# Front part of a Mamba block with a looked-up feed-forward: first indices ahead of the gate input, table, diagonals, 1 + e and the mask at other places

**Profiler page.** One profiled execution on the slowest core, in us unless ns is written; L12 is line 12 of the kernel. 1 busy time (PEld: TensorE's weight loads), 2 busy tenths in 40 slices (PEclk: granted clock), 3 DMA queues, 4 the chain that ended last, 5 costly groups with the idle time before them and its releaser, 6 DMA issues.

```text
span 260.4 us, 3284 instructions; the slowest of 8 cores (255.7 to 260.4 us)
## 1 busy us (share of the span) xinstructions
PE 216.1 (83%) x1077; PEld 115.4 (44%) x1077; DVE 235.3 (90%) x438; ACT 188.5 (72%) x301; POOL 119.6 (46%) x68
## 2 busy tenths in 40 slices
PE   7995896289898798879887986898805899999995
PEld 2441243035343343334343444443405688778771
DVE  0698899999999999999999999999999899999912
ACT  1228899646988868986788686999993599887210
POOL 0200640545627753884487358744711056445430
PEclk9999779559999999999999999899975699999999
DMA  6484276204638766779776559895100000000002
GB/s 128 110 247 128 65 226 163 81 0 78 211 116 236 184 131 194 176 167 220 188 199 156 133 133 255 176 168 110 46 0 0 4 1 3 0 0 3 0 0 81
DMA packets 13120, 29.39 MB, mean 113 GB/s; under 512 B 4368, under 2 KB 4752, under 8 KB 13104
## 3 DMA queue, kind: packets, MB, share of 16 engines
q1 hardware_dynamic: 8160, 21.40, 28.5%
q0 software_dynamic: 2016, 7.60, 15.8%
q10 hardware_dynamic: 2928, 0.19, 1.0%
HBM read 22.60 MB, written 0.56 MB: 89 GB/s over the span
## 4 chain that ended last, share of the span: by engine, by line
DVE 54%; PE 28%; issue 7%; DMA 7%; ACT 2%; SPq 1%; POOL 0%; DVEq 0%
DVE plane L617 23%; DVE h L704 21%; PE bank L952 15%; PE bank L847 5%; PE bank L961 5%; DMA idx_in<-in_idx_gu 4%; DMA win_sb<-in_win_t 3%; ACT idx_s L400 1%; PE bank L874 1%; DVE delta L671 1%; DVE pair L751 1%; DVE h L697 1%; DVE delta L675 1%; DVE du L682 1%; PE bank L917 1%
## 5 line engine op out<-in xcount | busy, mean ns | idle before, releaser
L847 PE MATMUL bank<-plane,table 128*128 128x512 f16 (+1 forms) x432 | 106.9, 391 | 0.2 <-DVE plane L617 0.2
L314 POOL TENSOR_TENSOR h<-du,b_rows 128x2048 f32<-128x2048 f32 x15 | 67.8, 4519 | 58.8 <-DVE plane L617 45.9
L617 DVE TENSOR_SCALAR plane<-idx_s 128x1024 f16<-128x1024 int16 (+1 forms) x216 | 74.6, 420 | 2.5 <-ACT idx_s L400 2.5
L704 DVE TENSOR_TENSOR_SCAN h<-bank,h 128x512 f32<-128x512 f32 x64 | 73.0, 1202 | 0.0
L847 PEld LDWEIGHTS bank<-plane,table 128*128 128x128 f16 x432 | 42.3, 100 | 58.8 <-DVE plane L617 21.6
L409 ACT ACTIVATE bank<-delta,neg_a 128x512 f32<-128x512 f32 x64 | 41.8, 688 | 8.7 <-DVE h L704 8.7
L917 PE MATMUL bank<-consts,h 128*128 128x128 f32 x128 | 25.8, 302 | 25.1 <-DVE h L704 24.8
L952 PE MATMUL bank<-xt_hi,w_gu 128*128 128x256 f16 (+1 forms) x176 | 40.2, 279 | 1.4 <-DVE xt_lo L816 1.4
L952 PE MATMUL bank<-xt_lo,w_gu 128*128 128x256 f16 (+1 forms) x176 | 40.2, 278 | 0.0
L388 ACT CAST w_gu<-bank 128x512 f16<-128x512 f32 (+1 forms) x44 | 24.5, 581 | 13.5 <-PE bank L847 13.2
L400 ACT ACTIVATE idx_s<-idx_in,consts 128x1024 int16<-128x1024 int32 (+1 forms) x27 | 30.9, 1143 | 3.4 <-DMA idx_in<-in_idx_gu 1.9
(11 more groups left out here) (110 smaller groups left out, 207.0 us busy)
## 6 DMA issues: line engine op xcount, KB each, us to landing
idx_in<-in_idx_gu SPq DMA_DIRECT2D x20, 512.0 KB, 4.2
b_rows<-b_scratch SPq DMA_DIRECT2D x8, 512.0 KB, 5.4
acc_d<-y_part POOLq DMA_DIRECT2D x7, 512.0 KB, 7.1
z_t<-y_part POOLq DMA_DIRECT2D x6, 512.0 KB, 6.4
idx_in<-in_idx_dn SPq DMA_DIRECT2D x10, 256.0 KB, 6.2
xg_sb<-in_x_gate SPq DMA_DIRECT2D x1, 1024.0 KB, 9.0
idx_d<-in_idx_dn POOLq DMA_DIRECT2D x1, 768.0 KB, 9.9
idx_in<-in_idx_gu SPq DMA_DIRECT2D x2, 384.0 KB, 3.3
```

The costliest lines, as they stand in the source:

```text
L314: pool.tensor_tensor(h[:, n % HSLOTS], du[:], b_rows[:, g % 2, n % GRP:n % GRP + 1, :].to_broadcast([P, ET, L]), ALU.mult).then_inc(S["db_ ...
L617: dve.tensor_scalar(plane[:, s % 2, q, 0:w], idx_s[:, s % 2, 0:w], float(q), None, ALU.is_equal).then_inc(S["planes_ready"], 1)
L704: dve.tensor_tensor_scan(h[:, n % HSLOTS, et, :], decay_bank(n, et)[:], h[:, n % HSLOTS, et, :], 0.0, ALU.mult, ALU.add).then_inc(S["scan_ ...
L847: m = pe.matmul(bank[DEC_BANK[k % 3]][:, 0:w], table[:, q, :], plane[:, s % 2, q, c:c + w], start=(q == 0), stop=(q == PLANES - 1))
```

**Old kernel.**

| what | us |
| --- | --- |
| median of the timed runs | 261.86 |
| profiled execution, its own time | 262.19 |
| its span on the slowest core (core 1) | 260.4 |
| VectorE busy in the span | 235.3 (90%) |
| TensorE, ScalarE, GpSimd busy | 216.1, 188.5, 119.6 |
| xpad of the first VectorE tile there, conv on VectorE starts | 11.74 |
| last conv matmul on TensorE ends | 19.98 |
| first index tile landed (issued at 9.81, behind the gate input) | 19.96 |
| last `u` tile ready; projection of its last two tiles on TensorE | 24.55; 24.59 to 27.82 |
| first softplus instruction of ScalarE, last one ends | 29.64; 39.08 |
| VectorE: first rounding instruction | 32.61 |
| VectorE: first state's product, 2.29 us long, starts | 45.80 |
| VectorE: product of the gate (1.20 us long) starts, behind the first state's scans | 52.60 |
| VectorE: first scan of the third state starts | 66.69 |

**Computes.**

```python
def mamba(hidden, z, in_proj_w, conv_w, conv_b, x_proj_w, dt_proj_w, dt_proj_b, A_log, D):
    x = einsum('ed,bld->bel', in_proj_w, hidden)             # 512 channels, 512 positions
    u = silu(causal_depthwise_conv(x, conv_w) + conv_b)      # 4 taps
    x_dbl = einsum('ke,bel->bkl', x_proj_w, u)               # 16 + 16 + 16 rows
    dt_lo, Bm, Cm = x_dbl[:, :16], x_dbl[:, 16:32], x_dbl[:, 32:]
    delta = softplus(einsum('er,brl->bel', dt_proj_w, dt_lo) + dt_proj_b)
    A = -exp(A_log)
    # over the positions l, for 16 states n:
    #   state = state * exp(delta_l * A) + delta_l * u_l * B_l ;  y_l = sum_n state * C_l
    y = (y + D * u) * silu(z)
    return swapaxes(y, 1, 2)

def ffn(x, lut, gate_idx, up_idx, down_idx):                 # lut of 16 numbers, 1376 x 512 indices
    h = silu(x @ lut[gate_idx].T) * (x @ lut[up_idx].T)
    return h @ lut[down_idx].T

x = x + mamba(ctx, layernorm(x))                             # z = layernorm(x)
x = x + ffn(layernorm(x))
```

**Change tried.** The load of the first index tile is issued ahead of that of the gate input. VectorE builds the decoding table before the convolution, and splits the first planes around the last `u` tile. GpSimd instead of ScalarE builds the four diagonals with D. The 1 + e of the softplus is made by ScalarE instead of VectorE. The mask for the positions before the sequence is put on the first half of `xdbl` in two copies of ScalarE, instead of on `du`, so that `du` is one instruction for each tile instead of two. ScalarE makes exp(A_log) behind the softplus, the first three decays ahead of the copies of step 0, and the copies of the skip term and of step 1 and the cast of step 3 behind the first state's last decay. Its table load and the tanh of the gate come after the next state's first three decays, and VectorE's product of the gate stands behind the planes of the first state.

```diff
@@ -101,8 +101,8 @@
         neg_a = sb("neg_a", [P, ET, DS])
         cw = sb("cw", [P, ET, KC])
         vec = sb("vec", [P, 3, ET])
-        halves = sb("halves", [P, 2 * ET + 1])
-        cb_half, d_half, keep_half = halves[:, 0:ET], halves[:, ET:2 * ET], halves[:, 2 * ET:2 * ET + 1]
+        halves = sb("halves", [P, 2 * ET])
+        cb_half, d_half = halves[:, 0:ET], halves[:, ET:2 * ET]
         consts = sb("consts", [P, 2 * P + 2])
         ident, stripe = consts[:, 0:P], consts[:, P:2 * P]
         below, keep = consts[:, 2 * P:2 * P + 1], consts[:, 2 * P + 1:2 * P + 2]
@@ -241,12 +241,12 @@
             sp.dma_start(xproj_sb[:], xproj_t.rearrange("(t p) k -> p t k", p=P)).then_inc(S["proj_loaded"], 16)
             sp.dma_start(dt_sb[:], dt_t).then_inc(S["proj_loaded"], 16)
             sp.wait_ge(in_loaded[KM - 1], 32)
+            load_idx(0)
             sp.dma_start(xg_sb[:], x_gate.rearrange("(s p) h -> p s h", p=P)).then_inc(S["xg_loaded"], 16)
-            load_idx(0)
             load_idx(1)
             load_idx(2)
 
-            sp.wait_ge(S["xdbl_copied"], 1)
+            sp.wait_ge(S["xdbl_copied"], 2)
             sp.dma_start(b_d, xdbl[DR:DR + DS, :]).then_inc(S["b_stored"], 16)
             sp.wait_ge(S["b_stored"], 16)
 
@@ -279,14 +279,17 @@
             pool.memset(half[:], -0.5).then_inc(S["half_ready"], 1)
             for et in range(ET):
                 pool.memset(xpad[:, et, 0:KC - 1], 0.0).then_inc(S["pad_zero"], 1)
-            pool.wait_ge(S["consts_loaded"], 16)
-            pool.tensor_scalar(keep_half, keep, 0.5, 1.0, ALU.mult, ALU.mult).then_inc(S["halves_ready"], 1)
             pool.wait_ge(S["cb_loaded"], 16)
             pool.tensor_scalar(cb_half, vec[:, 0, :], 0.5, 1.0, ALU.mult, ALU.mult).then_inc(S["halves_ready"], 1)
             pool.wait_ge(S["proj_loaded"], 32)
             pool.tensor_scalar(xproj_sb[:], xproj_sb[:], 0.5, 1.0, ALU.mult, ALU.mult).then_inc(S["proj_half"], 1)
             pool.wait_ge(S["vec_loaded"], 48)
             pool.tensor_scalar(d_half, vec[:, 2, :], 0.5, 1.0, ALU.mult, ALU.mult).then_inc(S["halves_ready"], 1)
+            pool.wait_ge(S["consts_loaded"], 16)
+            pool.wait_ge(S["halves_ready"], 2)
+            for et in range(ET):
+                pool.tensor_scalar(d_diag[:, et, :], ident, d_half[:, et:et + 1], 1.0, ALU.mult, ALU.mult)\
+                    .then_inc(S["skip_diag"], 1)
 
 
             pool.wait_ge(S["zstat"], ST + 3)
@@ -337,6 +340,7 @@
                 pool.wait_ge(S["y_even"], 16 * (DS // 2 - 1))
                 pool.tensor_tensor(acc_d[:], acc_d[:], z_t[:], ALU.add).then_inc(S["merged"], 1)
 
+            pool.wait_ge(S["zn_ready"], ST)
             for n in range(1, DS):
                 if n == DS - 1:
                     add(n - 2)
@@ -430,7 +434,7 @@
                 act.wait_ge(S["xp_ready"], i + 1)
                 act.copy(xpad[:, et, KC - 1:], bank[3 + et][:]).then_inc(S["xpad_ready"], 1)
             act.wait_ge(S["consts_loaded"], 16)
-            act.wait_ge(S["halves_ready"], 2)
+            act.wait_ge(S["halves_ready"], 1)
 
             for i, et in enumerate(U_ORDER):
                 if et < CONV_PE:
@@ -442,20 +446,15 @@
                 else:
                     act.wait_ge(conv_step[et - CONV_PE], KC)
                     act.activation(v_tanh[:, et, :], delta[:, et, :], ACT.Tanh, scale=0.5).then_inc(S["vh_ready"], 1)
-                if i == 1:
+                if i == 0:
                     cast(0)
-                    act.wait_ge(S["vec_loaded"], 48)
-                    act.activation(neg_a[:], neg_a[:], ACT.Exp).then_inc(S["setup_act"], 1)
-                    act.wait_ge(S["setup_act"], 1)
-                    act.mul(neg_a[:], neg_a[:], -1.0).then_inc(S["setup_act"], 1)
             act.preload_act_table_set("natural_log_exp_and_others")
-            act.wait_ge(S["halves_ready"], 3)
-            for et in range(ET):
-                act.mul(d_diag[:, et, :], ident, d_half[:, et:et + 1]).then_inc(S["skip_diag"], 1)
             act.wait_ge(S["xdbl_ready"], 1)
-            act.copy(xdbl[:], bank[6][0:NX, :]).then_inc(S["xdbl_copied"], 1)
+            act.mul(xdbl[:, 0:OWN], bank[6][0:NX, 0:OWN], keep[0:NX, :]).then_inc(S["xdbl_copied"], 1)
+            act.copy(xdbl[:, OWN:], bank[6][0:NX, OWN:]).then_inc(S["xdbl_copied"], 1)
             cast(1)
 
+            act.wait_ge(S["vec_loaded"], 48)
             for et in range(ET):
                 act.wait_ge(S["dt_ready"], et + 1)
                 act.wait_ge(S["u_ready"], U_ORDER.index(et) + 1)
@@ -466,28 +465,28 @@
                 act.wait_ge(S["abs_ready"], et + 1)
                 act.activation(v_half[:, et, :], v_half[:, et, :], ACT.Exp, scale=-1.0).then_inc(S["exp_ready"], 1)
                 act.wait_ge(S["exp_ready"], et + 1)
+                act.activation(v_tanh[:, et, :], v_half[:, et, :], ACT.Identity, bias=1.0).then_inc(S["w_ready"], 1)
                 act.activation(du[:, et, :], v_half[:, et, :], ACT.Ln, bias=1.0).then_inc(S["ln_ready"], 1)
+            act.activation(neg_a[:], neg_a[:], ACT.Exp).then_inc(S["setup_act"], 1)
+            act.wait_ge(S["setup_act"], 1)
+            act.mul(neg_a[:], neg_a[:], -1.0).then_inc(S["setup_act"], 1)
             act.wait_ge(S["ctt_ready"], 1)
             act.copy(ct[:], bank[6][:, 0:TT * NX].rearrange("p (t k) -> p t k", k=NX)[:, :, DR + DS:NX])\
                 .then_inc(S["ct_ready"], 1)
-            copy_units(0)
-            cast(2)
             act.wait_ge(S["ct_ready"], 1)
             for r in range(DEC_RING):
                 decay(r)
-            for tt in range(TT):
-                act.wait_ge(S["ud_ready"], tt + 1)
-                act.copy(acc_d[:, tt, :], bank[TURN_BANK[tt]][:]).then_inc(S["ud_copied"], 1)
-            copy_units(1)
-            cast(3)
-            act.preload_act_table_set("exp_and_others")
-
+            copy_units(0)
+            cast(2)
             for n in range(DS):
                 for r in range(n * ET + DEC_RING, (n + 1) * ET):
                     decay(r)
                 if n == 0:
-                    act.wait_ge(S["zn_ready"], ST)
-                    act.activation(z_tanh, zn, ACT.Tanh).then_inc(S["ztanh_ready"], 1)
+                    for tt in range(TT):
+                        act.wait_ge(S["ud_ready"], tt + 1)
+                        act.copy(acc_d[:, tt, :], bank[TURN_BANK[tt]][:]).then_inc(S["ud_copied"], 1)
+                    copy_units(1)
+                    cast(3)
                 if n == 1:
                     for tt in range(TT):
                         act.wait_ge(S["gzt_ready"], tt + 1)
@@ -500,6 +499,10 @@
                 if n + 1 < DS:
                     for r in range((n + 1) * ET, (n + 1) * ET + DEC_RING):
                         decay(r)
+                    if n == 0:
+                        act.preload_act_table_set("exp_and_others")
+                        act.wait_ge(S["zn_ready"], ST)
+                        act.activation(z_tanh, zn, ACT.Tanh).then_inc(S["ztanh_ready"], 1)
                     weigh(n)
                     for s in range(SCAN_STEPS[n], SCAN_STEPS[n] + early(n)):
                         copy_units(s)
@@ -608,12 +611,18 @@
             dve.wait_ge(step, 11)
             dve.tensor_tensor(lut_parts[:, :, 1], lut_half, lut_parts[:, :, 0], ALU.subtract).then_inc(step, 1)
 
-            def planes(s):
+            dve.wait_ge(step, 12)
+            dve.tensor_tensor(table[:].rearrange("p q (two c) -> p (q two) c", two=2),
+                              stripe[:, 0:HALF].unsqueeze(1).broadcast_to([P, 2 * PLANES, HALF]),
+                              lut_parts[:].rearrange("p q two -> p (q two)").unsqueeze(2)
+                              .broadcast_to([P, 2 * PLANES, HALF]), ALU.mult).then_inc(S["table_ready"], 1)
+
+            def planes(s, first=0, last=PLANES):
                 w = width(s)
                 dve.wait_ge(S["idx_cast"], s + 1)
                 if s >= 2:
                     dve.wait_ge(S["unit_ready"], unit_no(s - 1))
-                for q in range(PLANES):
+                for q in range(first, last):
                     dve.tensor_scalar(plane[:, s % 2, q, 0:w], idx_s[:, s % 2, 0:w], float(q), None,
                                       ALU.is_equal).then_inc(S["planes_ready"], 1)
 
@@ -636,14 +645,10 @@
                                              delta[:, et, :], ALU.mult, ALU.add).then_inc(conv_step[et - CONV_PE], 1)
             take(0)
             take(1)
-            dve.wait_ge(step, 12)
-            dve.tensor_tensor(table[:].rearrange("p q (two c) -> p (q two) c", two=2),
-                              stripe[:, 0:HALF].unsqueeze(1).broadcast_to([P, 2 * PLANES, HALF]),
-                              lut_parts[:].rearrange("p q two -> p (q two)").unsqueeze(2)
-                              .broadcast_to([P, 2 * PLANES, HALF]), ALU.mult).then_inc(S["table_ready"], 1)
-            planes(0)
             take(2)
+            planes(0, 0, 3)
```

(18 more changed lines are left out.)

**Estimate beforehand.** One serial chain where the change acts, then VectorE (235.3 of 260.4 us busy): 3.7 us gained by the first scan, 1.5 left at the second state, about 1.9 from the third to the end; 260.0 us, range 258.6 to 261.3.

**After the run.** Run time went up by 0.58%.

The changed kernel takes 263.63 us (median of four runs, 263.53 to 263.67) against 262.12 us (261.73 to 262.47) for the kernel before in the same session: ratio 1.0058, 95% interval 1.004 to 1.0075. It is slower by 1.5 us, where about 2 us less was forecast. A few executions of these kernels are 1 to 5% longer, nearly all of them at a lower granted clock on some of the cores; the ratios leave them out, and without them the medians of the kernel before beside the experiments are 261.33 and 261.31 us instead of the 261.43 and 261.68 us of all its executions.

What follows compares the result with a forecast made beforehand.

Steps and rivals of the forecast that it cites:

- Front part: Up to the first scan: du ready near 42, first scan near 44.4 instead of 48.12, 3.7 us gained.
- ScalarE's row behind the first scan: From first scan to tanh: ScalarE ends near 53.7, VectorE ends planes near 51.7 and stands still for 2 us.
- Gate product: Behind the first state's planes: VectorE takes 1.2 us, second state's scans start near 54.9 instead of 56.40.
- the sum: Up to the second state: 3.7 us gained, part lost, 1.5 us left; about 1.9 us lasting to the end.
- way to the other side: Before the second state: late ScalarE work and lower clock push the wait to 5 us, ending at 262.6 us; slower 0.04.
- From there the order is the old one: From the third state's start, near 64.8 instead of 66.69: old order, about 1.9 us lasting to the end.

**Why the prediction was wrong.**

**Main cause.** The order of the work behind the first state's scans was changed so that VectorE's gate product fell together with GpSimd's product for the third state. The two instructions, both with two operands in SBUF, exclude each other: GpSimd's, 4.52 us long, had started 1.83 us before, and VectorE's took 3.76 us instead of 1.20. With GpSimd held until the gate product was done, and nothing else changed, it took 1.23 us and the kernel 261.15 us, ratio to the kernel before 0.9989 (0.9962 to 1.0016) instead of 1.0058. Another 2.0 us are VectorE's wait for ScalarE's later tanh. With only ScalarE's and VectorE's new orders behind the first state's scans put into the kernel before, the kernel took 265.92 us, ratio 1.0157.

The Trainium skill, "SBUF — State Buffer", section "Who interferes with whom", states that "A DVE instruction with two SBUF inputs contends with a GpSimd instruction that reads SBUF", and its section "SBUF: two separate sides" that whichever of the two starts first has the shared ports for its whole instruction. For this pair the traces agree in both directions: VectorE second, 1.20 to 3.76 us, ending 1.07 us after GpSimd; VectorE first by 0.16 us, 1.22 us, and GpSimd 5.45 instead of 4.52 us.

**Point by point.**

- Front part: the first scan near 44.4 was forecast and came at 44.27 on the slowest core of the profile; this step held. But its gain was counted from 48.12, the slowest core of one execution. Over the eight cores the median moved from 45.9 to 44.1, 1.8 us, and the kernel with the changed front and the old orders behind it took 260.75 us, ratio 0.9951 (0.9917 to 0.9985), 1.3 us less: the 3.7 us counted on for this part were too many for a launch. A small slip in it: the last `u` tile was ready at 25.28 before; 24.55 is the end of the one ahead of it.
- ScalarE's row behind the first scan: its end was forecast near 53.7 and measured at 53.41, and VectorE's wait for the tanh, forecast as 2 us, was 1.91. Held. It costs 2.0 us of distance between the two states' first scans (10.31 us with GpSimd held, 8.32 with ScalarE's old order).
- Gate product: "then takes 1.2 us for the gate product" is the first step that failed. It took 3.76 us, 2.56 us more. The 1.20 us had been read at a place where GpSimd's product was just ending (0.09 us of overlap), while at the new place its next one has just begun: in both kernels it is let go by the end of the very planes behind which the gate product now stands. No term of the sum and no way to the other side had this meeting in it. So the second state's scans came at 57.13 instead of the forecast 54.9, and 0.73 us later than before, not 1.5 us earlier.
- Without this meeting the forecast still fails. With GpSimd held the front's 1.8 us and the 2.0 us lost by the late tanh cancel: the second state's first scan came at 54.2 in the median of the cores, as before, and the kernel was no faster (ratio 0.9989). The second term that was mis-sized is therefore the front's gain, 3.7 us in the sum and 1.8 us over the cores.
- "From there the order is the old one": nearly. TensorE stood still longer around the gate product and on the slowest core its granted clock was 0.68 of full speed from 64 to 70 us instead of 1.00; decoded units came late, and one decay held a scan by 0.81 us. With GpSimd held the clock in that stretch was 0.94 to 1.00 over the cores and no scan waited for a decay on any of them. This term was not in the sum.
- The way to the other side was named as late ScalarE work and a lower clock pushing the wait to 5 us. The loss of distance was 4.6 us (12.87 against 8.28), near that size, but more than half of it, 2.56 us, stood as no wait in the rows: it was a longer instruction.

**The sum as measured.** For the slowest cores: 3.85 us earlier at the first scan (48.12 to 44.27), 4.58 us lost up to the second state, 0.46 us more up to the last scan (183.91 to 185.10, a difference of 1.19), and 0.3 us behind it, within what cores of one kernel differ by: 1.5 us slower. A typical core lost far more than the launch shows: in the two profiled executions the median span of the eight cores went from 257.1 to 261.4 us, while the slowest went from 260.4 to 261.9. In the medians these are 1.8 us earlier at the first scan, 4.6 us lost up to the second state, 0.4 us more up to the last scan (181.5 to 184.6 in all) and 1.0 us behind it (75.6 to 76.6). Before, two late cores set the time (260.2 and 260.4); after, all eight are as late as these or nearly so (259.9 to 261.9). The 1.5 us also rest on four executions of the kernel before, at 262.12; beside the experiments its median was 261.3, by which the changed kernel would be 2.3 us slower.

**Open.** How the changed front's gain divides over the early table, the first index cast one `u` tile earlier, the split planes, the diagonals on GpSimd, 1 + e on ScalarE and the mask on the projection was not tried one by one. Index load and late exp(A_log) together gave 260.52 us, ratio 0.9965 (0.9939 to 0.9992), with the first scan at 45.3 in the median; the whole front reaches 44.1, so that some 1.2 us are left for the other parts together. That the lower clock made the late decay is argued from the rows, not isolated. What made the 1.0 us behind the last scan was not tried; on core 0 VectorE waits 5.7 us there for ScalarE's tanh instead of 4.1, at a granted clock of 0.91 instead of 0.93.

**What to carry to other kernels.**

When an instruction of VectorE with two SBUF operands is moved, look at what GpSimd does at the new place, and at what lets GpSimd go: its duration is a property of the place. If the two can meet, let VectorE's come first or make GpSimd wait, which cost nothing here, as its result was wanted one state later. And a gain read from the slowest core of one execution is a gain for that core; read all cores before counting it.

**What was not expected of the hardware.**

- The collision has a sharp edge. In the changed kernel GpSimd's product starts 0.08 us after the planes end; a VectorE instruction ready at that moment gets in first and loses nothing (1.22 us), one that comes 1.8 us later loses 2.56 us.
- The scans of VectorE, one operand in PSUM and one in SBUF, ran beside GpSimd's product at their usual length (four in 4.57 us while GpSimd ran from 44.40 to 48.91, four in 4.55 us behind its end at 56.13).
- Not every meeting costs so much. Beside four GpSimd instructions with one tile operand in SBUF (128x256, together 28.59 to 32.68 on core 5), VectorE's two-operand instructions of 128x512 took 0.68 to 0.88 us, against 0.68 to 0.69 elsewhere.
- Cores of one launch differ by up to 3.6 us at the first scan before and 3.1 us after. In the kernel before the two late cores were those whose index tile was last to land (19.96 on the latest). Six of the cores that are late in the profiles of the changed kernel and of the variants are ones whose first `xpad` copy started at 12.45 to 12.89 instead of about 10.6. Their loads were hardly later: in the changed kernel the first matmul of the input projection starts at 6.10 on the late core 6 and at 5.67 on core 5. But TensorE did the first ones at half the pace there, with weight loads of 0.34 us one every 0.85 us until 10.28, against 0.19 and 0.43 us on core 5 from 6.52 on, while the granted clock in these rows is 1.00 on both. What sets this off is not shown.
